# Media attention by head parity in 64-row tiles, keys and values without zeros, and a new order of stages

## The chip, the cores and the metric

The kernel runs on the 8 cores of one Trainium2 chip. The batch is cut over the cores: each has 4 of 32 sequences and does all four layers for them, without talking to another core. The time is the device time in microseconds of the slowest core; a version's time is the median of its runs.

A core has five engines with an instruction stream each: PE (TensorE, the matrix engine), ACT (ScalarE), DVE (VectorE), POOL (GpSimd) and SP (SyncE, which here only starts transfers). They wait for one another by semaphores. PE takes a stationary operand of up to 128 rows and 128 columns, streams a moving one past it, and writes sums into PSUM, which has eight banks of 128 rows and 512 f32 columns.

## What is computed

x has 32 sequences of 64 rows with 256 columns, the context 64 rows of 128 per sequence. Layer 0 attends to a memory with one head, layer 1 has causal self-attention, cross-attention to the context and a gated MLP with two sets of weights (a mask over the rows chooses between them). Layers 2 and 3, which the change touches, are alike: attention to the context ("media") with 16 heads of 64, and a feed-forward block:

```python
def media_layer(x, media, media_mask):                # x [S, 256], media [64, 128]
    q = layernorm(x, ln_q_g, ln_q_b) @ Wq * 64 ** -0.5    # [S, 1024]: 16 heads of 64
    k, v = split(media @ Wkv)                             # [64, 1024] each
    sim = einsum('bhid,bhjd->bhij', heads(q), heads(k))
    attn = softmax(where(media_mask, sim, -inf))
    out = einsum('bhij,bhjd->bhid', attn, heads(v))
    x = x + tanh(attn_gate) * (merge(out) @ Wo)
    h = gelu(layernorm(x, ln_ff_g, ln_ff_b) @ W1) @ W2    # 256 -> 1024 -> 256, erf form
    return x + tanh(ff_gate) * h
```

Keys and values come from the context alone, so they can be computed at any time after their weights are loaded.

## The kernel before

**Tiles and stages.** A core's four sequences are two tiles of 128 rows, g = 0 and 1, with two sequences each. Every engine has a function for each stage (`m_s(n, g, c)` on PE makes the scores of layer n, tile g, half c), and below the functions stands a list of their calls: that list, written out by hand for each engine, is the order of the work. An engine does its calls in that order alone, so a call that waits holds up all behind it. SP's list is fixed too. Matmuls on f32 operands are recorded as two passes each: an instruction of the program counts twice in the trace.

**Banks.** The table `BANK_USES` (line 114) names for each PSUM bank its uses in order, as (use, tile, readers). `fill` (L307) makes PE wait until the use before has been read, `full` makes a reader wait for PE, and `read` (L320) waits until a use has been read.

**Split weights.** The weights of layer 1's MLP and of layers 2 and 3 are used as the sum of two fp16 parts. A chunk of 512 columns gets its high part on ACT (`copy`, L887) or DVE (`w_high`, L1447) and its low part, chunk minus high part, on POOL (`w_low`, L1669). `mm3` then takes three fp16 matmuls for a product.

**Transfers of layer 3.** Its weights replace older ones. SP loads the key weights once the four key tiles of layer 2 (`k0.2`, `k1.2` of both tiles) are filled, the value weights after layer 0's gates (`z`), and the rest in four parts, after `dense`, `gu0`, `gu1` and `gu2` of layer 1 are filled for both tiles (L367 to L376). The high part of a chunk waits for its transfer.

**Keys and values of the media layers.** PE's `m_k` (L638) makes the keys of eight heads as four matmuls with 128 columns, `m_v` (L646) the values of eight heads as one with 512 columns. A pair of heads lies on the 128 rows of a key tile: head 2r on rows 0 to 63, head 2r + 1 on rows 64 to 127. ACT copies the keys into `KM`, whose layout has each head's keys in columns of their own and zeros on the rows of the other head:

```python
KM = tiles("km", [P, PR, NB, 2, S])
VM = tiles("vm", [P, NB, PR, 2 * HDM])
```

So one matmul with all 128 rows gives the scores of both heads of a pair (`m_s`, L670: a bias matmul for the mask, L675, and eight matmuls of 64 queries by 128 columns, L680). Half c of the scores is heads 8c to 8c + 7 and needs the keys and queries of that half only. `VM` is laid out likewise: the rows of one sequence's values, zeros on the rows of the other; `m_pv` (L687) has 16 matmuls of 128 rows to a half. Both layers share `KM` and `VM`, which POOL fills with zeros once (`setup_zeros`, L1647), and ACT's copies write the nonzero blocks only: two copies a key tile (64 rows by 512, L1044), four a value tile (64 rows by 256, L1052).

**Softmax.** `exps` and `normalise` treat half 0 by a shift on DVE (L1368), one exponential on ACT (L978), and sum, reciprocal and product on DVE; half 1 by a maximum on DVE, eight exponentials on ACT with the shift as bias and the sum as by-product (L973), and reciprocal and product (L1381) on DVE. PE then transposes the probabilities (`probs_T`, L523), ACT copies them, and `m_pv` multiplies them with the values. `m_wo` (L701) takes the result as high part (ACT) and low part (DVE, `m_at`, L1487).

**Norms.** A layer norm is statistics on DVE (L1250 to L1254), the root on POOL (`rsqrt`, L1638), the normalised rows on DVE (`m_rows`, L1453), two transposes on PE (L462), scale, shift and split on DVE (`scaled`, L1458).

**The order around the change.** Keys and values of layer 2 stand in layers 0 and 1; all eight key and value groups of layer 3 stand in layer 2, because `KM` and `VM` come free tile by tile there. In layer 1, POOL's spread of the cross keys (L337, `l1_cspread`) feeds the cross scores (L576), and gate-and-up (`l1_gu`, L612, 48 matmuls a block) follows the third norm, for which `l1_rows`, `l1_x3T` on ACT scale and transpose.

## Time and profile before

| | us |
|---|---|
| median of 3 runs (lowest, highest) | 183.84 (183.28, 184.59) |
| the profiled execution, its own time | 183.09 |
| its span on core 7, the slowest | 181.2 |
| spans of the eight cores | 178.7 to 181.2 |
| busy on core 7: PE | 159.1 (88%) |
| ACT | 120.2 (66%) |
| DVE | 119.4 (66%) |
| POOL | 83.4 (46%) |
| PE's share of the chain that ended last | 66% |

The span reaches from the first instruction of a core to its last; the execution's own time has some 1.9 us more. Busy times are means over stages with different limits, so the table only says that PE is the fullest engine. Which wait ends last in a stage is read from the timeline and the windows. In the trace, names stand without tile numbers: `k` is a media query or an fp16 activation as well as a key tile of layer 1 (they share memory), `km` and `vm` are media keys and values, `e` a softmax half, `pT` transposed probabilities or normalised rows, `at` an attention output, `cT` the context, `wA`, `wB` and `w0` weights.

### The profile page before, as it was taken

The numbers are of one execution on the slowest core, as the hardware profiler recorded it, in microseconds if no ns is written. First come the engines' busy times: TensorE is split into PE (matmuls) and PEld (weight loads), VectorE is DVE, ScalarE is ACT, GpSimd is POOL, SyncE is SP. The second block draws the span as 40 slices with busy tenths as digits, with TensorE's granted clock in tenths as the row PEclk, the third lists the DMA queues.
The fourth block names the chain that finished last, engine by engine and source line by source line (L and its number), as shares of the span: only waits on it lengthen the run. The fifth ranks groups of instructions, "written<-read, shape, count | busy, mean of one in ns | idle before, by whom it ended". The sixth has DMA issues, their size and how long they took to land.

```text
span 181.2 us, 4571 instructions; the slowest of 8 cores (178.7 to 181.2 us)
## 1 busy us (share of the span) xinstructions
PE 159.1 (88%) x1770; PEld 126.5 (70%) x1770; DVE 119.4 (66%) x265; ACT 120.2 (66%) x359; POOL 83.4 (46%) x83
## 2 busy tenths in 40 slices
PE   0999979999759855988999999999999998989793
PEld 0767966755426423976696789879888886868793
DVE  0072389998977535949869687856577596667641
ACT  2233786697768968857832299999678758863440
POOL 8920278517662887566992328705603302012100
PEclk9999999999996995799999999999999999999999
DMA  5999999999730350000028500000000000000001
GB/s 99 251 290 302 352 334 325 331 338 329 260 109 0 119 233 0 5 0 0 4 86 274 224 4 0 4 2 4 0 4 0 4 0 0 4 4 0 4 0 58
DMA packets 4408, 19.73 MB, mean 109 GB/s; under 512 B 610, under 2 KB 1956, under 8 KB 2852
## 3 DMA queue, kind: packets, MB, share of 16 engines
q1 hardware_dynamic: 4388, 19.46, 33.1%
q8 instruction: 14, 0.23, 0.5%
q14 instruction: 6, 0.05, 0.1%
HBM read 19.19 MB, written 0.26 MB: 107 GB/s over the span
## 4 chain that ended last, share of the span: by engine, by line
PE 66%; DVE 11%; ACT 10%; issue 6%; POOL 3%; DMA 2%; POOLq 0%; SPq 0%; ACTq 0%; DVEq 0%
PE bank_A L386 14%; PE bank_B L386 14%; PE bank_D L386 13%; PE bank_C L386 12%; ACT e L973 6%; DVE e L1381 2%; DMA w<-in_w_mem 2%; POOL wA L1672 2%; PE bank_A L680 2%; DVE wA L1449 1%; PE bank_B L680 1%; PE bank_C L680 1%; DVE mx L1364 1%; DVE y L1334 1%; PE bank_D L523 1%
## 5 line engine op out<-in xcount | busy, mean ns | idle before, releaser
L1672 POOL TENSOR_TENSOR wA<-wA 128x512 f16<-128x512 f32 x33 | 40.2, 1227 | 23.8 <-ACT wA L887 17.4
L1672 POOL TENSOR_TENSOR wB<-wB 128x512 f16<-128x512 f32 x16 | 18.9, 1188 | 18.2 <-ACT wB L887 18.2
L1638 POOL TENSOR_TENSOR stats<-stats,neghalf 128x1 f32<-128x1 f32 x16 | 9.3, 578 | 26.8 <-DVE stats L1254 22.7
L1381 DVE TENSOR_TENSOR e<-e,mx 128x512 f32<-128x512 f32 x16 | 14.4, 903 | 0.6
L1449 DVE CAST wA<-wA 128x512 f16<-128x512 f32 x17 | 10.5, 637 | 3.9 <-POOL wA L1672 3.7
L887 ACT ACTIVATE wA<-wA 128x512 f16<-128x512 f32 x16 | 10.0, 632 | 1.9 <-DMA wA<-in_w 1.6
L887 ACT ACTIVATE wB<-wB 128x512 f16<-128x512 f32 x16 | 9.8, 631 | 0.2
L386 PEld LDWEIGHTS bank_B<-k,wA 128*128 128x128 f16 x84 | 6.5, 118 | 3.3 <-issue 3.3
L386 PE MATMUL bank_C<-wA,at 128*128 128x256 f16 x72 | 8.5, 272 | 0.2 <-DVE at L1492 0.2
L386 PE MATMUL bank_B<-k,wA 128*128 128x128 f16 x84 | 6.8, 257 | 1.9 <-DVE k L1414 1.9
L1498 DVE TENSOR_TENSOR at<-e,at 128x512 f16<-128x512 f32 x8 | 5.5, 690 | 4.2 <-ACT at L1079 4.2
L386 PEld LDWEIGHTS bank_C<-wA,at 128*128 128x128 f16 x72 | 6.8, 98 | 1.3 <-issue 0.6
L1453 DVE TENSOR_SCALAR pT<-x,stats 128x256 f32<-128x256 f32 x8 | 4.1, 515 | 5.4 <-POOL stats L1638 5.4
L978 ACT ACTIVATE e<-e 128x512 f32<-128x512 f32 x8 | 5.1, 639 | 3.5 <-DVE e L1368 3.5
L1379 DVE RECIPROCAL mx<-mx 128x8 f32<-128x8 f32 x16 | 3.2, 202 | 6.2 <-ACT e L973 6.0
L973 ACT ACTIVATE e<-bank_A,mx 128x64 f32<-128x64 f32 x24 | 7.1, 326 | 0.1
L887 ACT ACTIVATE k<-bank_A 128x512 f32<-128x512 f32 (+1 forms) x5 | 2.9, 571 | 6.5 <-PE bank_A L386 6.5
L973 ACT ACTIVATE e<-bank_B,mx 128x64 f32<-128x64 f32 x24 | 7.1, 333 | 0.0
L386 PE MATMUL bank_A<-wA,y 128*128 128x256 f32 x24 | 5.9, 389 | 1.1 <-DVE y L1334 1.1
L386 PE MATMUL bank_A<-cT,w 128*128 128x128 f32 x8 | 2.3, 438 | 5.0 <-DMA w<-in_w_mem 5.0
L1305 DVE TENSOR_REDUCE mx<-bank_C 128x1 f32<-128x128 f32 x2 | 0.6, 292 | 8.9 <-PE bank_C L386 8.8
L887 ACT ACTIVATE vm<-bank_C 64x256 f32<-64x256 f32 x16 | 6.1, 378 | 0.2
(324 smaller groups left out, 473.0 us busy)
## 6 DMA issues: line engine op xcount, KB each, us to landing
wB<-in_w SPq DMA_DIRECT2D x5, 1024.0 KB, 31.5
wA<-in_w SPq DMA_DIRECT2D x4, 1024.0 KB, 12.1
wA<-in_w SPq DMA_DIRECT2D x2, 1536.0 KB, 11.3
wA<-in_w SPq DMA_DIRECT2D x1, 1792.0 KB, 27.6
wA<-in_w SPq DMA_DIRECT2D x2, 512.0 KB, 9.9
wA<-in_w SPq DMA_DIRECT2D x1, 768.0 KB, 21.5
w<-in_w_gate SPq DMA_DIRECT2D x1, 512.0 KB, 5.7
wB<-in_w SPq DMA_DIRECT2D x1, 512.0 KB, 4.0
```

The lines of the kernel that those rows point to most:

```text
L386: last = nc.tensor.matmul(out_ap, lhsT, rhs, start=start and i == 0, stop=stop and i == len(terms) - 1)
L680: last = nc.tensor.matmul(ps[of_sequence(b), j * P:(j + 1) * P], Q[g][:, r, of_sequence(b)], KM[g][:, r, b].rearrange("p a s -> p (a s)"), ...
L887: return nc.scalar.activation(dst, src, ACT.Copy, scale=scale)
L973: last = nc.scalar.activation(e[c][g][:, own], ps[:, own], ACT.Exp, bias=mx[c][g][:, 0, h:h + 1], accum_out=mx[c][g][:, 1, h:h + 1])
L978: nc.scalar.activation(e[c][g][:], e[c][g][:], ACT.Exp).then_inc(a[g]["exp"], 1)
L1379: nc.vector.reciprocal(mx[c][g][:, 0, :], mx[c][g][:, 1, :]).then_inc(a[g]["rinv"], 1)
L1381: nc.vector.tensor_tensor(heads(e[c][g][:]), heads(e[c][g][:]), mx[c][g][:, 0, :].unsqueeze(2).broadcast_to([P, NH // NC, S]), ALU.mult).t ...
L1449: nc.vector.tensor_copy(split_parts(n, i)[0], loaded_chunk(n, i)).then_inc(s_high[n], 1)
L1453: nc.vector.tensor_scalar(xn[g], x[g], stats[g][:, 6:7], stats[g][:, 9:10], ALU.subtract, ALU.mult).then_inc(sM[g]["xn"], 1)
L1498: nc.vector.tensor_tensor(lo, e[c][g][:], hi, ALU.subtract).then_inc(sM[g]["h"], 1)
L1638: nc.gpsimd.tensor_tensor(stats[g][:, 9:10], stats[g][:, col:col + 1], neghalf[:], ALU.pow).then_inc(sems["r"], 1)
L1672: nc.gpsimd.tensor_tensor(lo, loaded_chunk(n, i), hi, ALU.subtract).then_inc(s_split[n], 1)
```

## The change

**Keys and values.** Each of layers 2 and 3 gets key and value tiles of its own, without zeros. A key tile is the 128 rows by 512 columns that PE made, in one copy. `m_v` now makes four matmuls, each with a sequence's rows and every other head pair's values (256 columns), into the upper or lower 64 rows, and ACT copies them at once. The fills with zeros go, and those that stay (`VC`, `V1` of layer 1) move behind the second `l0_rsqrt`.

**Scores by parity.** `m_s(n, g, a)` makes the scores of the eight heads of parity a: 16 matmuls of 64 rows by 64 columns. It reads the key and query tiles of both halves. `m_pv(n, g, z)` makes the output of every other head pair (z) by 16 matmuls of 64 rows, and reads the values and transposed probabilities of both halves. `m_wo` takes its weight rows accordingly.

```diff
-        KM = tiles("km", [P, PR, NB, 2, S])
+        KM = {n: tiles(f"km{n}", [P, PR, NB, S]) for n in (2, 3)}
...
-        VM = tiles("vm", [P, NB, PR, 2 * HDM])
+        VM = {n: tiles(f"vm{n}", [P, NB, PR // 2, 2 * HDM]) for n in (2, 3)}
...
             def m_v(n, g, c):
...
-                mm(ps[:], [(cT[g], WV[n][:, c * 512:(c + 1) * 512])]).then_inc(done, 1)
+                w = WV[n][:, c * 512:(c + 1) * 512].rearrange("p (m x d) -> p m x d", x=2, d=2 * HDM)
+                for b in range(NB):
+                    for x_ in range(2):
+                        last = mm(ps[half(x_), b * D:(b + 1) * D].rearrange("p (m d) -> p m d", m=2),
+                                  [(cT[g][:, of_sequence(b)], w[:, :, x_, :])])
+                last.then_inc(done, 1)
...
-            def m_s(n, g, c):
-                ps, done = fill(pe, f"s{c}.{n}", g)
+            def m_s(n, g, a):
+
+                ps, done = fill(pe, f"s{a}.{n}", g)
                 pe.wait_ge(s_set["media"], 1)
-                read(pe, f"k{c}.{n}", g)
-                read(pe, f"q{c}.{n}", g)
+                for c in range(NC):
+                    read(pe, f"k{c}.{n}", g)
+                    read(pe, f"q{c}.{n}", g)
...
-                for j in range(NJ):
-                    r = c * NJ + j
+                for r in range(PR):
                     for b in range(NB):
-                        last = nc.tensor.matmul(ps[of_sequence(b), j * P:(j + 1) * P], Q[g][:, r, of_sequence(b)],
-                                                KM[g][:, r, b].rearrange("p a s -> p (a s)"), start=False, stop=j == NJ - 1)
+                        last = nc.tensor.matmul(ps[of_sequence(b), r * S:(r + 1) * S], Q[g][half(a), r, of_sequence(b)],
+                                                KM[n][g][half(a), r, b, :], start=False, stop=r == PR - 1)
                 last.then_inc(done, 1)
...
-            def m_pv(n, g, c):
-
-                ps, done = fill(pe, f"pv{c}.{n}", g)
-                read(pe, f"v{c}.{n}", g)
-                read(pe, f"t{c}.{n}", g)
-                for j in range(NJ):
-                    r = c * NJ + j
+            def m_pv(n, g, z):
+
+                ps, done = fill(pe, f"pv{z}.{n}", g)
+                for c in range(NC):
+                    read(pe, f"v{c}.{n}", g)
+                    read(pe, f"t{c}.{n}", g)
+                for m in range(PR // 2):
                     for b in range(NB):
+                        at = m * P + b * S
                         for a in range(2):
-                            own = slice(a * HDM, (a + 1) * HDM)
-                            at = j * P + b * S
-                            last = mm(ps[own, at:at + S], [(VM[g][:, b, r, own], probs(g, r, b))])
+                            last = mm(ps[half(a), at:at + S], [(VM[n][g][half(z), b, m, half(a)], PT[a][g][half(z), at:at + S])])
                 last.then_inc(done, 1)
...
-                last = mm3(ps[:, 0:D], [(parts(at16[g], m), split_weight(n, WM_O - WM_Q + m * D, D))
-                                        for m in range(c * NJ, (c + 1) * NJ)], start=c == 0, stop=c == NC - 1)
+                last = mm3(ps[:, 0:D], [(parts(at16[g], c * NJ + m), split_weight(n, WM_O - WM_Q + (2 * m + c) * D, D))
+                                        for m in range(NJ)], start=c == 0, stop=c == NC - 1)
...
             def m_k(n, g, c):
-                act.wait_ge(s_set["zeros"], 2)
                 ps, done = full(act, f"k{c}.{n}", g)
-                for a in range(2):
-                    own = slice(a * HDM, (a + 1) * HDM)
-                    last = copy(KM[g][own, c * NJ:(c + 1) * NJ, :, a, :], ps[own, :].rearrange("p (r b s) -> p r b s", b=NB, s=S))
-                last.then_inc(done, 1)
+                copy(KM[n][g][:, c * NJ:(c + 1) * NJ].rearrange("p r b s -> p (r b s)"), ps[:]).then_inc(done, 1)
 
             def m_v(n, g, c):
-                act.wait_ge(s_set["zeros"], 3)
                 ps, done = full(act, f"v{c}.{n}", g)
-                for b in range(NB):
-                    v = ps[of_sequence(b), :].rearrange("p (r a d) -> p r a d", a=2, d=HDM)
-                    for a in range(2):
-                        last = copy(VM[g][of_sequence(a), b, c * NJ:(c + 1) * NJ, a * HDM:(a + 1) * HDM], v[:, :, a, :])
-                last.then_inc(done, 1)
+                copy(VM[n][g][:, :, 2 * c:2 * c + 2, :], ps[:].rearrange("p (b m d) -> p b m d", b=NB, m=2)).then_inc(done, 1)
...
-                for buffers in (VC, KM, VM, V1):
+                for buffers in (VC, V1):
...
-            l1_cspread(1)
```

**Order.** `BANK_USES` is new throughout, and the lists of PE, ACT, DVE and POOL hold the same calls in a new order. As layer 3's keys and values have tiles of their own, they no longer wait for layer 2's: three groups, `m_k(3,1,0)`, `m_v(3,0,0)` and `m_k(3,0,1)`, stand ahead of layer 1's first gate-and-up; `m_k(3,0,0)` stands among the blocks of tile 0; `m_v(3,0,1)`, `m_k(3,1,1)` and `m_v(3,1,1)` stay in layer 2; `m_v(3,1,0)` goes into layer 3, ahead of its first value products. On ACT the last high part, `w_high(3, 15)`, moves behind tile 0's two gelus of layer 3.

PE, end of layer 1's attention, before: from the second half of tile 1's self-attention products (`pT1_1,v1_1`) by the value group of layer 2 (`wB,cT`) and the dense block (`wA,at_1`) to the transposes of tile 0's third norm (`cst,pT0_0`, four).

```order
L386 MATMUL bank_A0<-pT1_1,v1_1 32x64 x8
L386 MATMUL bank_C0<-wB,cT 128x512
L386 MATMUL bank_D1<-wA,at_1 128x512 x2
L523 MATMUL bank_A1<-cst,e0_0 128x128 x4
L523 MATMUL bank_B1<-cst,e1_0 128x128 x4
L594 MATMUL bank_D1<-pT0_0,vc_0 32x64 x8
L594 MATMUL bank_A1<-pT1_0,vc_0 32x64 x8
L386 MATMUL bank_B0<-wA,at_0 128x256
L462 MATMUL bank_A1<-cst,pT0_1 128x128 x2
L386 MATMUL bank_A0<-y_1,wA 128x128 x2
L471 MATMUL bank_D1<-cst,pT0_0 128x128 x4
```

And in the changed kernel, where `cT,wB` is a key group of layer 3 and `w0,cT` a value group:

```order
L383 MATMUL bank_D1<-pT1_1,v1_1 32x64 x8
L383 MATMUL bank_A1<-wA,at_1 128x512 x2
L520 MATMUL bank_B1<-cst,e0_0 128x128 x4
L383 MATMUL bank_B0<-cT,wB 128x128 x4
L520 MATMUL bank_C1<-cst,e1_0 128x128 x4
L591 MATMUL bank_A1<-pT0_0,vc_0 32x64 x8
L591 MATMUL bank_C1<-pT1_0,vc_0 32x64 x8
L459 MATMUL bank_B1<-cst,pT0_1 128x128 x2
L383 MATMUL bank_D1<-wA,at_0 128x256
L383 MATMUL bank_C1<-y_1,wA 128x128 x2
L383 MATMUL bank_D1<-w0,cT 64x256 x4
```

The dense block of tile 1 follows the products at once, a key group of layer 3 stands between the two transposes and a value group behind the cross queries of tile 1.

PE, from the end of layer 1's last down block (`wA,k1_1`) into layer 2, before: queries of tile 0 (`y_0,wB`), the mask's bias, scores (`km_0,k1_0`), key groups of layer 3 (`cT,wB`).

```order
L386 MATMUL bank_D1<-wA,k1_1 128x512 x12
L386 MATMUL bank_B1<-y_0,wB 128x128 x24
L386 MATMUL bank_D1<-wA,k1_1 128x512 x5
L675 MATMUL bank_B0<-media_bias,bf_masks 128x512
L680 MATMUL bank_B0<-km_0,k1_0 64x128 x8
L386 MATMUL bank_C1<-y_0,wB 128x128 x24
L386 MATMUL bank_A1<-cT,wB 128x128 x4
L462 MATMUL bank_D1<-cst,pT0_1 128x128 x2
L675 MATMUL bank_A0<-media_bias,bf_masks 128x512
L680 MATMUL bank_A0<-km_0,k1_0 64x128 x8
L386 MATMUL bank_C0<-cT,wB 128x128 x4
```

And in the changed kernel, with `w0,cT` a value group of layer 3:

```order
L383 MATMUL bank_C1<-wA,k1_1 128x512 x11
L383 MATMUL bank_A0<-y_0,wB 128x128 x24
L383 MATMUL bank_C1<-y_0,wB 128x128 x24
L680 MATMUL bank_C1<-media_bias,bf_masks 128x512
L684 MATMUL bank_C1<-km2_0,k1_0 64x64 x16
L459 MATMUL bank_A1<-cst,pT0_1 128x128 x2
L680 MATMUL bank_B1<-media_bias,bf_masks 128x512
L684 MATMUL bank_B1<-km2_0,k1_0 64x64 x16
L383 MATMUL bank_A0<-w0,cT 64x256 x4
L383 MATMUL bank_B0<-y_1,wB 128x128 x24
L383 MATMUL bank_C1<-y_1,wB 128x128 x24
```

The scores of either parity now come behind both query groups, and of the layer-3 groups that stood between them one value group is left.

POOL around the spread of tile 1's cross keys (`kcT`, 1024 columns), before, with the low parts of weights (`wA`, `wB`) and the root of tile 0's second norm (`stats`):

```order
L1672 TENSOR_TENSOR wA<-wA 128x512 x3
L332 TENSOR_TENSOR k_1<-kT,cst 128x512
L1672 TENSOR_TENSOR wA<-wA 128x512 x2
L1638 TENSOR_TENSOR stats<-stats,neghalf 128x1
L1672 TENSOR_TENSOR wA<-wA 128x512 x3
L332 TENSOR_TENSOR k_1<-kcT,cst 128x1024
L1672 TENSOR_TENSOR wA<-wA 128x512
L1672 TENSOR_TENSOR wB<-wB 128x512
```

And in the changed kernel:

```order
L329 TENSOR_TENSOR k_0<-kcT,cst 128x1024
L1666 TENSOR_TENSOR wA<-wA 128x512 x2
L329 TENSOR_TENSOR k_1<-kT,cst 128x512
L329 TENSOR_TENSOR k_1<-kcT,cst 128x1024
L1632 TENSOR_TENSOR stats<-stats,neghalf 128x1
L1666 TENSOR_TENSOR wA<-wA 128x512 x4
L1666 TENSOR_TENSOR wB<-wB 128x512
```

Tile 1's spread has moved ahead of tile 0's root and of the low parts behind it.

## Rows read from the trace of the kernel before

**Rows 1.** The cores: span and mean granted TensorE clock.

```profile
core 2: 179.3 us, clock 0.990
...
core 7: 181.2 us, clock 0.971
```

**Rows 2.** Windows: length; busy PE, PEld, DVE, ACT, POOL; PEclk, DMA share, GB/s.

```profile
24.00:70.35 46.35, 37.87 (x274) 23.96 (x275) 36.11 (x68) 36.04 (x126) 29.75 (x26) 0.94 0.67 224
70.35:95.93 25.58, 24.10 (x328) 21.16 (x329) 19.87 (x40) 16.66 (x49) 18.43 (x17) 0.91 0.08 23
95.93:141.21 45.28, 45.21 (x570) 37.26 (x568) 32.65 (x73) 35.44 (x93) 18.32 (x19) 1.00 0.13 48
141.21:178.55 37.34, 34.63 (x508) 29.95 (x505) 23.70 (x52) 21.73 (x62) 4.99 (x6) 1.00 0.02 5
```

**Rows 3.** The same view, two stretches around the clock's fall.

```profile
64.00:65.00 1.00, 0.00 (x0) 0.00 (x0) 0.00 (x0) 0.97 (x3) 0.97 (x2) 0.92 0.93 393
65.00:75.00 10.00, 8.77 (x60) 6.63 (x61) 6.76 (x12) 8.05 (x29) 7.61 (x7) 0.50 0.07 29
```

**Rows 4.** Timeline of PE, layer 1: start us, us, engine, line, instructions [idle].

```profile
55.81 1.13 PE L386 MATMUL bank_C<-wB,cT 128*128 128x512 f32 x2
56.77 1.88 PE L386 MATMUL bank_D<-wA,at 128*128 128x512 f32 x4
...
65.27 1.19 PE L386 MATMUL bank_A<-y,wA 128*128 128x128 f32 x4 [1.53 <-ACT y L940]
...
70.35 5.08 PE L386 MATMUL bank_B<-k,wA 128*128 128x128 f16 x48 [0.96 <-DVE k L1414]
75.27 2.84 PE L386 MATMUL bank_D<-k,wA 128*128 128x128 f16 x48
```

**Rows 5.** Timeline of DVE, softmax products of layer 1, tile 1.

```profile
49.01 0.69 DVE L1381 TENSOR_TENSOR e<-e,mx 128x512 f32<-128x512 f32 x1
...
51.31 2.37 DVE L1381 TENSOR_TENSOR e<-e,mx 128x512 f32<-128x512 f32 x1
```

**Rows 6.** Timeline of POOL, the cross-key spread of tile 1.

```profile
51.23 1.91 POOL L332 TENSOR_TENSOR k<-kcT,cst 128x1024 f32<-128x1024 f32 x1
```

**Rows 7.** Timeline of ACT before gate-and-up of layer 1.

```profile
67.87 0.63 ACT L887 ACTIVATE wA<-wA 128x512 f16<-128x512 f32 x1 [1.09 <-DMA wA<-in_w]
```

**Rows 8.** Timeline of SP's queue, the issue of layer 3's weight parts.

```profile
58.74 37.74 SPq L376 DMA_DIRECT2D wA<-in_w  x4
```

**Rows 9.** ACT's groups by form: operation, count | busy, mean ns | idle.

```profile
L887 ACT ACTIVATE vm<-bank_C 64x256 f32<-64x256 f32 x16 | 6.1, 379 | 0.2
...
L887 ACT ACTIVATE km<-bank_D 64x512 f32<-64x512 f32 x6 | 3.5, 590 | 0.1
L887 ACT ACTIVATE pT<-bank_A 128x512 f32<-128x512 f32 x5 | 3.1, 620 | 2.6 <-PE bank_A L523 2.6
```

**Rows 10.** Timeline of PE: self-attention scores (first, last of 16 rows); layer 2.

```profile
31.77 0.43 PE L513 MATMUL bank_C<-k,y 64*64 64x256 f32 x1
...
32.49 0.38 PE L513 MATMUL bank_D<-k,y 64*64 64x256 f32 x1
...
111.08 1.09 PE L680 MATMUL bank_C<-km,k 128*64 128x128 f32 x16
112.00 1.10 PE L386 MATMUL bank_A<-pT,vm 128*64 128x64 f32 x32
...
115.80 1.16 PE L386 MATMUL bank_B<-cT,wB 128*128 128x128 f32 x8
```

**Rows 11.** Timeline of DVE, from residual to normalised rows, start of layer 3.

```profile
141.41 0.49 DVE L1480 SCALAR_TENSOR_TENSOR x<-bank_A,gates,x 128x256 f32<-128x256 f32 x1 [0.52 <-PE bank_A L386]
...
143.43 0.41 DVE L1453 TENSOR_SCALAR pT<-x,stats 128x256 f32<-128x256 f32 x1 [0.66 <-POOL stats L1638]
```

**Rows 12.** Timeline of PE, two waits of layer 3.

```profile
152.11 0.38 PE L675 MATMUL bank_A<-media_bias,bf_masks 128*128 128x512 bf16 x1 [0.46 <-ACT k L887]
...
168.88 0.41 PE L462 MATMUL bank_A<-cst,pT 128*128 128x128 f32 x2 [1.28 <-DVE pT L1453]
```

373 lines of the change are left out of this document (187 added, 186 removed), and 47 rows, old and new, of the table BANK_USES.

## The prediction

> **What bounds the kernel now.** I read the page first and then the cores, since the time is that of the slowest of eight. Their spans go with the granted TensorE clock: core 7 has 0.971 and 181.2 us, core 2 has 0.990 and 179.3 us [rows 1]. So the clock is worth about 2 us between cores. The profiled execution took 183.09 us, 1.9 us more than core 7's span, and lies 0.75 us under the median of the three runs, 183.84 us. All sums are made on core 7 and then moved to the median.
>
> Next come the busy times by stage, cut where PE starts the first gate-and-up matmuls of layer 1 (70.35), ends the last (95.93), starts layer 3's queries (141.21) and ends the last matmul (178.55) [rows 2]. The third stretch, layer 2, is the one to look at: PE is busy 45.21 of 45.28 us. In the first PE has 8.5 us of idle time, in the second 1.5, in the fourth 2.7. By that view, work taken out of layer 2 pays in full and work put into layer 1's holes is free. Whether it does depends on what is late once PE is not, so I walked the new orders through these stretches, each instruction at its row's duration.
>
> The clock: PE did nothing from 64 to 65, the clock fell to 0.50 (1.2 of 2.4 GHz) and stayed there until 75 [rows 3]. The first gate-and-up block therefore took 5.08 us; the next, with the same 48 matmuls, 2.84 [rows 4].
>
> Last, the waits in layer 1: one softmax product on DVE took 2.37 us where its twin took 0.69 [rows 5]. It ended 0.54 us after POOL's spread of the cross keys, which ran beside it for 1.91 us [rows 6]. ACT waited 1.09 us for layer 3's first weights ahead of the copy that releases the gate-and-up matmuls [rows 7]; SP had issued that transfer at 58.74, after the second dense block, and ACT got it 9.1 us later [rows 8].
>
> **The change part by part.** *Copies on ACT.* A value tile was four copies of 379 ns, now one of 128x512; a key tile two of some 590 ns, now one. One copy of that size takes 0.62 us [rows 9]. That is 8 x 0.9 + 8 x 0.57 = 11.8 us less of ACT. ACT is busy 36.0 of 46.35 us in the first stretch and never the fullest engine [rows 2], so this pays only where a copy stands ahead of something late.
>
> *POOL.* The zeros of keys and values go; they were filled while POOL waited for the first norm, so 0. The cross-key spread of tile 1 moves ahead of tile 0's second rsqrt, to about 43 to 45 us by my walk, and that rsqrt, behind it in POOL's queue, is ready no later than now. The product of 51.31 then meets at most a weight split of 1.2 us: between 0 and 1.7 us gained, I take 1.1.
>
> *Matmuls.* Scores now are 16 of 64x64 on 64 rows instead of 8 with 128 columns on all rows, in one bank. No row shows 64-row tiles of 64 columns. Nearest, where a row counts an f32 matmul twice: 16 of 64 columns on 128 rows took 1.10 us, the 8 old ones 1.09. Four 64x64 tiles in alternation pass 8 x 256 columns in 1.10 us, twice the rate [rows 10]. So a stage costs between -0.55 and 0 us; I take 0, since within a stage all matmuls have one row half and only the column halves alternate, as now. Value products: the same. The value projection becomes four of 256 columns in two column halves for one of 512 (0.96 us from start to start [rows 4]): 0 to +0.15 each; +0.05.
>
> The Trainium skill speaks for the lower end: "TensorEngine Tiling (Array Packing)", sections Theoretical Speedup and Key Properties, has up to twice the speed for a contraction of 64 or less, as tiles work independently. By that the sum would be some 4 us lower; it is a rival below.
>
> *Layer 1, to 70.35.* A value tile of layer 2 no longer stands between the value product and the dense block (0.96 us), the lock above is shorter (1.1), and tile 0's dense block no longer follows a value projection and its four copies (1.0). The sum is 3.1 us. The added keys and values of layer 3 (two groups before the second cross scores and one before gate-and-up; a key group is 1.16 us in its row [rows 10], of which I take 1.0 as its place in the queue, the rest lying under the next stage) lie in waits: for the softmax of the second half, for the normalised rows (1.53 [rows 4]), and for the copy behind the DMA. Their weights are there: SP loads them once layer 2's last key tile is filled, now ahead of the first scores, and nothing but the rest of the same queue is before them. That DMA is late next: its issue moves with the dense block by some 2.6 us, and its 9.1 us stay. I get gate-and-up at 67.5: -2.8. Ends: -4 (nothing late next) and 0 (another POOL operation takes the lock's place, the rest waits for the DMA).
>
> *Gate-and-up of layer 1, 70.35 to 95.93.* PE is now about three quarters busy from 52 to 67.5, and its longest hole is 1.5 us, just ahead of gate-and-up. If the clock stays at 2.4 GHz there, 5.08 - 2.84 = 2.2 us go. Key tile 0 of layer 3 adds 0.95, and stands where PE waits for tile 1's copies, in the 1.5 us of idle time [rows 2], of which I find 0.3 left. I take -2.2 + 0.95 - 1.2 = -2.4; the ends are -3.7 (all idle time and the clock's price go, the key tile is free) and +1.0 (neither goes).
>
> *Layer 2, 95.93 to 141.21.* Out go three key groups and two value groups, 3 x 1.0 + 2 x 0.95 = 4.9 us of a full PE. Against that, the waits that I find:
> - A parity's scores need both query groups. The second group's copy (0.6 us and its signals) now has nothing beside it on PE: 0.8.
> - The first transpose needs the softmax of the half, which ACT reaches after the eight exponentials of the other half and a weight copy: 1.0.
> - The second norm of tile 0: residual to normalised rows is 2.4 us on DVE and POOL [rows 11], and was covered by keys and values of layer 3: 1.0.
> - Hidden blocks: the low parts on DVE, the last weight split on POOL and tile 1's norm were covered by three value groups: 0.5 + 0.45 + 0.4 + 0.3.
> - At the start DVE is behind by one gate product, as the last down block comes before the queries: 1.0.
> These are 5.45, plus 0.25 of small ones: the stretch gets 0.8 us longer. Ends: -4.9, all else hidden, and +2.5, if each softmax product meets a split on POOL as at 51.31.
>
> *Layer 3, 141.21 to 178.55.* One value group enters (0.95) and does lie in a wait. Scores need both query groups: the second scores of a tile started without that now, with one wait of 0.46 [rows 12]. The value products need both transposed halves, and ACT copies the second only after the eight exponentials of the other tile: by my walk they start 2.4 us later in the stage than now. The second tile's norm is late as before (1.28 [rows 12]), now 0.95. The last weight split stands behind two gelus, so the first tile's second product can't fill that wait any more. By my walk the end is 39.4 us after the begin instead of 37.3: +2.1. Ends: 0 and +3.5.
>
> Sum: -2.8 - 2.4 + 0.8 + 2.1 = -2.3 us on 183.09, or 180.8; at the median 181.5 us, 1.3% less. A measurement of this kernel can tell about 1% (1.84 us) from no change.
>
> **The rivals.**
> *The clock falls all the same.* For it: it fell on core 7 after one idle microsecond [rows 3], and a hole of 1.5 us remains at the same place; one core of eight is enough. Against: the 12 us before that hole are fuller. Then the 2.2 us stay: 183.7.
>
> *The waits of layers 2 and 3 are longer (slower).* The mechanism is one chain: query copy, scores of both groups, eight exponentials, product, transposed copy, and the value product last. In layer 3 nothing else stands beside it on PE, and each of the eight softmax products of both layers can meet a weight split on POOL of 1.2 us, since ACT now makes the copies that feed those splits between its exponentials. If each product loses half a split on the path, it is 181.5 + 8 x 0.6 = 186.3; it decides for slower once layers 2 and 3 together lose over 7.1 us instead of 2.9. For it: 2.37 us against 0.69 [rows 5]. Against: ACT has 11.8 us less to do, and most splits come at the same stages as now.
>
> *PE stays the bound in layer 2.* If the new order hides those waits, as the full PE of [rows 2] suggests it did before, 4.9 us come out instead of 0.8 going in: 181.5 - 5.7 = 175.8; half of that, 178.6. Against it stand the rows by which the fillers covered the norms.
>
> *Four tiles at once.* If consecutive stages of both row halves overlap, layer 2's eight stages lose 8 x 0.55 = 4.4 us: 177.1. Against: matmuls leave in order, and one stage holds one row half.
>
> **How the numbers follow.** Forecast 0.40, clock 0.22, slower chain 0.20, PE-bound 0.13, four tiles 0.05. About two thirds of the forecast's own spread (180.2 to 183.0) lies under 182.0. Faster by over 1%: 0.40 x 0.65 + 0.13 + 0.05 and a tenth of the clock's case, 0.46. Slower by over 1% (over 185.7): three quarters of the slower chain and a tenth of the clock's case, 0.17. Within: 0.37. The range leaves out about half of the PE-bound and four-tile cases below and half of the slower chain above: 177.5 to 186.0.
>
> **What would show it.** Right: gate-and-up starts near 67.5 and takes 2.7 us; the product after tile 1's second scores is under 1.5 us; score stages are as long as now; in layer 2 PE idles 4 to 6 us, mostly before scores, transposes and norms; layer 3 takes over 38.5 us. Wrong: a clock of 0.50 after 60 us; layer 2 with PE full and under 42 us; score stages near 0.55 us; or layer 1 no earlier at gate-and-up.

## The result and the profile after

The changed kernel takes 185.96 us (median of 14 runs, 184.69 to 187.99) where the kernel before took 183.24 beside it: a ratio of 1.0147, 95% interval 1.0116 to 1.0179. It is slower by 1.5%, and the forecast was 1.3% less. Times are medians of all executions, while ratios, here and below, leave out single long ones, so the two can differ. The profiled execution took 187.70 us, more than the median, because one core was late from the start, as the cores show (span, granted clock):

```profile
core 3: 183.0 us, clock 0.972
core 4: 179.9 us, clock 1.000
...
core 6: 185.9 us, clock 0.991
```

Before, the longest spans belonged to the lowest clocks [rows 1]. Now the longest one, core 6's, has the same clock as three shorter ones, so something that this column does not show costs it some 5 us. Core 4 kept a clock of 1.000. Its windows, cut as those of before [rows 2] (length; busy PE, PEld, DVE, ACT, POOL; clock, DMA share, GB/s):

```profile
23.89:66.70 42.81, 38.37 (x319) 26.43 (x319) 33.16 (x70) 32.90 (x124) 31.60 (x30) 1.00 0.71 241
66.70:89.83 23.13, 22.43 (x336) 19.79 (x337) 16.45 (x38) 15.39 (x44) 15.33 (x15) 1.00 0.13 34
89.83:136.66 46.83, 41.58 (x616) 33.56 (x614) 34.41 (x73) 27.80 (x74) 20.24 (x20) 1.00 0.13 42
136.66:177.20 40.54, 35.58 (x579) 30.66 (x578) 24.24 (x52) 21.97 (x61) 6.25 (x7) 1.00 0.02 5
```

The first two stretches got shorter, the last two longer. In layer 2 PE did 45.21 us of work in 45.28 before; now it does 41.58 in 46.83: 3.6 us less work, and 5.25 us of waits. For all cores, a stage is taken from its first matmul to the first of the next in PE's timeline; only gate-and-up ends with its own last matmul, as in [rows 2], so the rest of the down blocks counts to layer 2. Medians of the eight cores:

| stage | before | after | difference | forecast |
|---|---|---|---|---|
| layer 0, from the first matmul | 19.41 | 20.86 (18.74 to 24.35) | +1.45 | no term |
| layer 1, to gate-and-up | 46.16 | 42.81 | -3.35 | -2.8 |
| gate-and-up | 24.61 | 23.13 | -1.48 | -2.4 |
| layer 2 | 45.63 | 48.47 (46.83 on two cores) | +2.84 | +0.8 |
| layer 3 | 37.34 | 40.52 | +3.18 | +2.1 |
| sum | | | +2.64 | -2.3 |

The sum agrees with the medians of the runs (185.96 - 183.24 = +2.72).

**Layer 0.** PE's timeline of core 6 (start us, us, engine, line, instructions, idle before):

```profile
5.04 1.06 PE L383 MATMUL bank_C<-w,cT 128*128 128x256 f32 x2
...
9.60 1.19 PE L383 MATMUL bank_C<-bias_row,ones_row 1*128 1x256 f32 x2 [0.73 <-DMA w<-in_w_gate]
10.71 2.07 PE L383 MATMUL bank_C<-w,xT 128*128 128x256 f32 x4
...
16.86 2.07 PE L383 MATMUL bank_D<-w,xT 128*128 128x256 f32 x4
...
22.00 0.60 PE L383 MATMUL bank_B<-k,pT 128*128 128x256 f32 x2
```

Two passes of 256 columns take 1.06 us at 5.04 and 0.60 at 22.00, four take 2.07 at 10.71 and at 16.86 where core 4 has 1.13: until about 20 us everything runs at half rate. Every core starts so; on core 4 it has ended by 9.9. What precedes the long stretch is a wait of 0.73 us for the gate's weights. On cores 0, 3 and 5 the fall itself is on record: the rate had doubled after 7 us, and behind waits of 1.46, 1.62 and 1.43 us for the same weights the clock was at its lower level until about 14. Core 0:

```profile
10.60:13.80 3.20, 3.20 (x14) 2.75 (x13) 0.67 (x3) 0.28 (x1) 0.00 (x0) 0.50 1.08 327
```

But core 2 waits 0.87 us and keeps the full rate, and core 1, with no such wait, has half rate until 14.5 and 20.87 us in all, so the wait is not the whole cause. The new order puts `l0_gate_x(1)`, which needs them, right behind the first scores; before, both scores stood ahead of it.

**The clock in layer 2.** Core 2, the second norm of tile 0 and the first feed-forward blocks, and the window around them:

```profile
118.44 0.41 PE L459 MATMUL bank_B<-cst,pT 128*128 128x128 f32 x2 [1.56 <-DVE pT L1447]
...
121.86 2.64 PE L383 MATMUL bank_B<-y,wB 128*128 128x128 f16 x24 [1.17 <-DVE y L1460]
124.29 3.33 PE L383 MATMUL bank_A<-wB,at 128*128 128x256 f16 x24
```

```profile
122.00:126.00 4.00, 4.00 (x35) 3.61 (x34) 1.35 (x3) 3.08 (x5) 1.08 (x1) 0.58 0.00 0
```

PE waits 1.56 us and again 1.17; then 24 matmuls take 2.64 us at a granted clock of 0.58 (its lower level, 1.2 GHz, for most of the window). On core 4, with the same waits, the clock holds:

```profile
121.52 1.50 PE L383 MATMUL bank_B<-y,wB 128*128 128x128 f16 x24 [1.17 <-DVE y L1460]
122.85 2.78 PE L383 MATMUL bank_A<-wB,at 128*128 128x256 f16 x24
```

Six of eight cores lose 1.5 to 2.1 us so. In layer 1 the clock falls no more: the first gate-and-up block takes 2.84 us where [rows 4] had 5.08.

**Layer 3.** Core 4, the waits of PE, and ACT's copies that two of them wait for:

```profile
140.53 0.38 PE L680 MATMUL bank_D<-media_bias,bf_masks 128*128 128x512 bf16 x1 [0.80 <-ACT k L890]
140.83 1.15 PE L684 MATMUL bank_D<-km,k 64*64 64x64 f32 x32
...
146.95 0.38 PE L680 MATMUL bank_C<-media_bias,bf_masks 128*128 128x512 bf16 x1 [0.78 <-ACT k L890]
...
150.84 1.08 PE L383 MATMUL bank_B<-w,cT 128*64 128x256 f32 x8
152.66 0.97 PE L383 MATMUL bank_C<-pT,vm 64*64 64x64 f32 x26 [0.74 <-ACT pT L890]
```

```profile
146.21 0.60 ACT L890 ACTIVATE k<-bank_C 128x512 f32<-128x512 f32 x1 [1.61 <-PE bank_C L383]
...
149.52 0.34 ACT L976 ACTIVATE e<-bank_C,mx 128x64 f32<-128x64 f32 x1
...
151.84 0.68 ACT L890 ACTIVATE pT<-bank_A 128x512 f32<-128x512 f32 x1
```

Each tile's scores wait 0.8 us for the second query copy. The value products wait, behind a value group of 1.08, for the second transposed half, which ACT copies only after the eight exponentials of the other tile (149.52 to 151.84). They start 16.00 us into the layer, against 12.85 before: these 3.15 us are nearly the whole +3.18. Before, on core 7, whose layer 3 begins at 141.21 [rows 2], they had no wait:

```profile
154.06 1.15 PE L386 MATMUL bank_A<-pT,vm 128*64 128x64 f32 x32
```

A score stage takes 1.15 us in 64-row tiles, 1.09 before [rows 10].

### The profile page after: what moved, and what is told of

Its sections match the earlier page's. It is cut to its first block, busy times and chain, and to the rows that moved or that the text cites. A ratio compares the mean times of both kernels' runs of the same rounds, so it can differ in the third digit from the quotient of the medians.

```text
span 185.9 us, 4886 instructions; the slowest of 8 cores (179.9 to 185.9 us)
## 1 busy us (share of the span) xinstructions
PE 162.6 (87%) x1946; PEld 129.3 (70%) x1946; DVE 116.0 (62%) x265; ACT 107.1 (58%) x327; POOL 76.4 (41%) x79
## 4 chain that ended last, share of the span: by engine, by line
PE 52%; DVE 20%; ACT 16%; issue 5%; DMA 3%; SPq 1%; POOL 1%; DVEq 0%; ACTq 0%
PE bank_C L383 12%; PE bank_D L383 12%; ACT e L976 9%; PE bank_B L383 9%; PE bank_A L383 8%; DMA w<-in_w_gate 3%; DVE mx L1358 3%; DVE y L1452 2%; DVE e L1362 1%; DVE y L1460 1%; ACT e L981 1%; SPq L349 1%; PE bank_D L684 1%; DVE pT L1447 1%; DVE e L1375 1%
## 5 line engine op out<-in xcount | busy, mean ns | idle before, releaser
L1632 POOL TENSOR_TENSOR stats<-stats,neghalf 128x1 f32<-128x1 f32 x16 | 9.2, 574 | 44.5 <-DVE stats L1248 41.4
L1375 DVE TENSOR_TENSOR e<-e,mx 128x512 f32<-128x512 f32 x16 | 12.0, 751 | 0.6
L890 ACT ACTIVATE k<-bank_C 128x512 f32<-128x512 f32 (+1 forms) x7 | 4.0, 570 | 13.0 <-PE bank_C L383 13.0
L383 PE MATMUL bank_D<-k,wA 128*128 128x128 f16 x132 | 7.9, 219 | 1.1 <-DVE k L1408 1.1
L383 PEld LDWEIGHTS bank_D<-k,wA 128*128 128x128 f16 x132 | 7.6, 98 | 1.6 <-issue 1.3
L383 PE MATMUL bank_C<-wA,k 128*128 128x512 f16 x34 | 8.3, 379 | 0.3 <-DVE k L1431 0.2
L976 ACT ACTIVATE e<-bank_C,mx 128x64 f32<-128x64 f32 x24 | 7.2, 342 | 1.9 <-DVE mx L1358 1.9
L976 ACT ACTIVATION_READ_ACCUMULATOR e<-bank_B,mx 128x1 f32 x32 | 7.2, 226 | 0.0
L1371 DVE TENSOR_REDUCE mx<-e 128x8 f32<-128x512 f32 x8 | 5.4, 680 | 2.2 <-ACT e L981 2.1
L383 PE MATMUL bank_A<-wB,at 128*128 128x256 f16 x48 | 5.9, 283 | 0.0
L383 PE MATMUL bank_C<-wA,y 128*128 128x256 f32 x24 | 5.7, 382 | 0.2 <-DVE y L1328 0.2
```

The costliest lines, as they stand in the source:

```text
L383: last = nc.tensor.matmul(out_ap, lhsT, rhs, start=start and i == 0, stop=stop and i == len(terms) - 1)
L890: return nc.scalar.activation(dst, src, ACT.Copy, scale=scale)
L976: last = nc.scalar.activation(e[c][g][:, own], ps[:, own], ACT.Exp, bias=mx[c][g][:, 0, h:h + 1], accum_out=mx[c][g][:, 1, h:h + 1])
L1371: nc.vector.tensor_reduce(mx[c][g][:, 1, :], heads(e[c][g][:]), AX.X, ALU.add).then_inc(a[g]["sum"], 1)
L1375: nc.vector.tensor_tensor(heads(e[c][g][:]), heads(e[c][g][:]), mx[c][g][:, 0, :].unsqueeze(2).broadcast_to([P, NH // NC, S]), ALU.mult).t ...
L1632: nc.gpsimd.tensor_tensor(stats[g][:, 9:10], stats[g][:, col:col + 1], neghalf[:], ALU.pow).then_inc(sems["r"], 1)
```

## The experiments

Ratios are to the kernel before on the same chip, with 95% intervals; the change itself stands at 1.0147. Where matmuls are added, nothing uses their results.

**Layer 0's old order in the changed kernel** (PE's list; ACT, DVE and the banks accordingly):

```diff
             l0_scores(0)
-            l0_gate_x(1)
-            l0_probs(0)
             l0_scores(1)
-            l0_read(0)
             l0_gate_x(0)
+            setup_shares(0)
+            l0_probs(0)
+            l0_probs(1)
+            l0_read(0)
+            setup_rope(0)
             l0_gate(0)
+            l0_gate_x(1)
...
```

> The changed kernel with layer 0 alone in the order of the kernel before (PE, ACT, DVE). Theory (late start): in the new order PE waits between its first stages, for the gate weights and for the second memory copy behind an exponential, and its first matmuls run at the lower clock for longer. Then from PE's first matmul to layer 1's first projections it is 19.0 to 19.8 us on every core again (18.7 to 24.4 in the changed kernel), everything behind it as in the changed kernel, and the ratio to the kernel before is 1.000 to 1.008 instead of 1.015. Rival (the spread of the cores at the start is that of their transfers, whatever the order): the stretch still differs by over 2 us between cores, and the ratio stays between 1.012 and 1.018.

184.48 us, 1.0057 [1.0025, 1.009]. Layer 0 takes 18.88 to 19.66 us on all cores, the rest is as in the change. Core 6 now:

```profile
4.78 1.06 PE L385 MATMUL bank_A<-w,cT 128*128 128x256 f32 x2
...
9.30 0.69 PE L385 MATMUL bank_B<-bias_row,ones_row 1*128 1x256 f32 x2
9.93 1.13 PE L385 MATMUL bank_B<-w,xT 128*128 128x256 f32 x4
```

With the second scores ahead of the gate there is no wait at 9.3 us, and the half rate has ended there. Over half of the loss was layer 0's order.

**Only the second scores ahead of the gate** (PE; on ACT `l0_memory(1)` ahead of `l0_exp(0)`, on DVE `l0_max(1)` behind `l0_max(0)`):

```diff
             l0_scores(0)
+            l0_scores(1)
             l0_gate_x(1)
             l0_probs(0)
-            l0_scores(1)
```

> The changed kernel with one pair of stages of layer 0 exchanged: tile 1's scores ahead of its gate matmuls, with the copy and the maximum that belong to them. Theory (PE's wait for the gate weights between its first stages is what keeps it at the lower clock): from PE's first matmul to layer 1's first projections 18.8 to 20.0 us on all cores, ratio 1.003 to 1.010. Rival (the other moves in layer 0 have their part): over 20.5 us on some cores, and a ratio of 1.010 or more.

187.05 us, 1.02 [1.014, 1.026]: no gain. Seven cores have 19.1 to 20.3 us in layer 0, but core 5 waited 0.82 us for the transfer of x and had half rate until about 15.4, 22.91 in all, and on two cores the clock fell in layer 3 (42.0). That one move does not repair layer 0. Over the profiles with the new order there (the change and four runs below that leave it alone) 14 of 40 cores had over 20.5 us in layer 0; over the eleven with the old order, the kernel before among them, 3 of 88. So the old order makes a long start rare and does not exclude it.

**Matmuls in the waits of layer 2** (four ahead of tile 0's second transposes, three ahead of the first feed-forward block):

```diff
-            def rows_T(use, g, ready, count):
+            def rows_T(use, g, ready, count, warm=0):
...
+                warm_pe(ps, g, warm)
...
+                warm_pe(ps, g, 3 if (n, g, c) == (2, 0, 0) else 0)
```

> The changed kernel with seven extra matmuls whose results are overwritten: four in PE's wait of 1.57 us before tile 0's second transposes of layer 2, three in the wait of 1.17 us behind them. Theory (these two waits let the clock fall): no granted clock of 0.50 in layer 2 on any core; from layer 2's first queries to layer 3's it is 42.3 to 42.8 us on all cores (42.4 on two cores, 44.0 to 44.6 on six in the changed kernel); the time goes down by 1.0 to 1.7 us, a ratio of 1.006 to 1.010. Rival (the clock falls at some place in each execution, as it did in layer 1 before): it falls elsewhere, and the ratio stays between 1.012 and 1.018.

184.71 us where the kernel before took 183.18: 1.008 by the medians, 1.0033 [1.0003, 1.0064] as a ratio. From its queries on, layer 2 takes 42.35 to 42.43 us on all eight cores, against 44.07 as median in the change and 42.4 on its two undisturbed cores; layer 0 keeps its spread (18.97 to 22.92), and in layer 3 the clock now fell on one core (42.05). Core 2:

```profile
117.53 0.44 PE L468 MATMUL bank_B<-cst,pT 128*128 128x128 f32 x2 [0.61 <-DVE pT L1457]
...
120.95 1.51 PE L386 MATMUL bank_B<-y,wB 128*128 128x128 f16 x24 [0.38 <-DVE y L1470]
122.30 2.78 PE L386 MATMUL bank_A<-wB,at 128*128 128x256 f16 x24
```

The norm is no earlier; only PE's idle time is cut to 0.61 and 0.38, and the blocks keep the full clock. So the fall is a cost of waiting on top of the wait.

**Both repairs**, the edits of the first and the third experiment together:

```diff
-            l0_gate_x(1)
...
+                warm_pe(ps, g, 3 if (n, g, c) == (2, 0, 0) else 0)
```

> The changed kernel with layer 0 in the order of before and the seven extra matmuls in layer 2's waits; layer 3 as in the changed kernel. Theory (the two causes add up): layer 0 takes 18.8 to 19.7 us, layer 2 from queries to queries 42.3 to 42.5, layer 3 40.5 on at least six cores, ratio 0.994 to 1.000. Rival (a clock that doesn't fall in layer 2 falls in layer 3): layer 3 takes 41.9 us or more on most cores, ratio 1.003 or more.

182.69 us, 0.9969 [0.9939, 1.0]. The two defects together cost 1.8%; without them the change is as fast as the kernel before. Layer 3 was 40.5 us on four cores, where at least six were expected, and 42.0 to 42.1 on four: the clock now fell there.

**Two more matmuls each in three waits of layer 3**, besides (`m_s` and `m_pv`):

```diff
+                        warm_pe(ps, g, 2 if (n, g, a) in ((3, 0, 0), (3, 1, 1)) else 0)
...
+                warm_pe(ps, g, 2 if (n, g, z) == (3, 0, 0) else 0)
```

> The kernel with two repairs and six more extra matmuls in three waits of layer 3, ahead of two score stages and of the first value products. Theory: layer 3 takes 40.4 to 40.7 us on all eight cores, ratio 0.988 to 0.997. Rival (the extra matmuls delay the scores and products behind them): layer 3 takes 40.9 us or more, and the ratio isn't below that of the two repairs.

183.26 us, 0.9971 [0.9933, 1.0009]: layer 3 takes 40.8 us on every core, at a clock of 0.998 to 1.000, but the added matmuls cost 0.3 themselves, so it lies between the two expectations. With its clock held on all cores the change comes out equal to the kernel before, whose own clock falls on all eight.

**The kernel before, with its own hole filled** (four matmuls ahead of tile 1's cross queries, two ahead of gate-and-up):

```diff
+                warm_pe(ps, g, 4 if g == 1 else 0)
...
+                warm_pe(ps, g, 2 if (g, c) == (0, 0) else 0)
```

> The kernel before with six extra matmuls whose results are overwritten: four in PE's wait of 1.53 us ahead of tile 1's cross queries, two in its wait of 0.96 us ahead of the first gate-and-up block. Theory (these waits let the clock fall in layer 1): no granted clock of 0.50 from 55 to 80 us, from the second dense block to gate-and-up 12.4 to 12.8 us and gate-and-up itself 23.0 to 24.0 us (24.6 at the median core before), ratio 0.985 to 0.995. Rival (it falls elsewhere instead): ratio 0.997 or more.

182.66 us, 0.9963 [0.9933, 0.9992], between the two expectations. Gate-and-up takes 23.4 to 23.7 us on five cores, 24.3 to 25.1 on three. So the gain that the forecast saw in gate-and-up comes with no parity at all, and with it the kernel before equals the repaired change.

That is the time of the slowest core, and on some cores the clock still falls. Cores whose clock held from layer 1's first projections to the last matmul can be compared directly: that stretch takes 151.9 us here (cores 0, 2 and 6) and 153.2 to 153.3 in the change with both repairs (cores 0, 3, 4 and 7). With the clock out of play, the change is some 1.3 us longer.

**Parity's waits alone, in the kernel before.** Both needs in layer 3 only:

```diff
-                read(pe, f"k{c}.{n}", g)
-                read(pe, f"q{c}.{n}", g)
+                for i in (range(NC) if n == 3 else (c,)):
+                    read(pe, f"k{i}.{n}", g)
+                    read(pe, f"q{i}.{n}", g)
...
-                read(pe, f"v{c}.{n}", g)
-                read(pe, f"t{c}.{n}", g)
+                for i in (range(NC) if n == 3 else (c,)):
+                    read(pe, f"v{i}.{n}", g)
+                    read(pe, f"t{i}.{n}", g)
```

> The kernel before, with nothing but two more waits in its layer 3: its scores wait for the keys and queries of both halves, its value products for the values and transposed probabilities of both halves, as the parity stages must. Theory (that need makes layer 3 longer by itself): layer 3 takes 38.2 to 39.4 us instead of 37.3, and the ratio is 1.004 to 1.011. Rival (the order of before hides it): 37.3 to 37.7 us, and 0.998 to 1.003.

188.69 us, 1.0286 [1.0243, 1.0329]; layer 3 takes 42.0 us on three cores and 42.9 to 43.1 on five. The direction was expected, the size was not. Then each need by itself, with the first or the second half of that edit:

> The kernel before, in which layer 3's score stages alone wait until both halves of their tile's queries are copied, as parity needs; products as before. Theory (the query copy behind the exponentials on ScalarE is the costly need): layer 3 takes 39.5 to 41.5 us instead of 37.3. Rival (the products' wait is the costly one): below 38.5 us here, and 40 or more with the products' wait alone.

186.45 us, 1.0206 [1.0162, 1.025]; layer 3: 40.33 us on six cores, 41.3 and 41.4 on the two whose clock fell.

> The kernel before, in which layer 3's value-product stages alone wait until both halves of their tile's transposed probabilities are copied, as parity needs; scores as before. Theory (this is the cheaper need): layer 3 takes 38.0 to 38.9 us instead of 37.3. Rival: 40 us or more.

184.56 us, 1.0092 [1.0055, 1.0128]; layer 3: 39.02 us on all cores, 0.1 us over the expected range. The three, in this order, at the waits that decide (cores 0, 0 and 1):

```profile
150.17 0.58 PE L676 MATMUL bank_C<-media_bias,bf_masks 128*128 128x512 bf16 x1 [2.29 <-ACT k L889]
150.68 1.98 PE L681 MATMUL bank_C<-km,k 128*64 128x128 f32 x16
...
156.51 1.15 PE L386 MATMUL bank_A<-pT,vm 128*64 128x64 f32 x32 [0.78 <-ACT pT L889]
```

```profile
150.24 0.38 PE L676 MATMUL bank_C<-media_bias,bf_masks 128*128 128x512 bf16 x1 [2.29 <-ACT k L888]
150.54 1.09 PE L681 MATMUL bank_C<-km,k 128*64 128x128 f32 x16
```

```profile
152.87 1.15 PE L386 MATMUL bank_A<-pT,vm 128*64 128x64 f32 x32 [0.78 <-ACT pT L888]
```

The scores' need costs 3.0 us (40.33 - 37.34), the products' 1.7, both 4.7: they add up to the 42.0 of the cores with a steady clock. The larger one is the second tile's query copy, which on ACT stands right behind the eight exponentials of the first tile: 2.29 us. In the changed kernel that wait is 0.78, and layer 3 takes 40.5 instead of 42.0. On the cores that were longer than that, the scores behind the 2.29 us ran at half rate (1.98 instead of 1.09).

**Parity in the old order** (the new functions and tiles, the stages in the order of before except for the moves that parity forces; against the kernel before, PE and then ACT):

```diff
-            m_s(2, 0, 0)
...
             m_k(3, 0, 0)
+            m_s(2, 0, 0)
...
-            m_pv(2, 0, 0)
...
+            m_pv(2, 0, 0)
             m_pv(2, 0, 1)
...
-            m_pv(2, 0, 0)
             m_pT(2, 0, 1)
+            m_pv(2, 0, 0)
```

> The new tiles, copies and parity stages in the order and banks of the kernel before; only tile 0's first scores of layer 2 go behind both query groups, its first value products behind both transposes, and one copy on ACT with them. Theory (the new order costs, not the parity): layer 0 takes 19.0 to 19.8 us, layers 1 and 2 are as before or up to 1 us shorter, layer 3, with no group of its own, is 37.5 to 38.7 us (37.3 before, 40.5 in the changed kernel), and the ratio is 0.994 to 1.006. Rival (the parity costs by itself, as its scores and products need both halves): layer 3 is over 39.5 us, and the ratio 1.010 or more.

203.31 us in the median and 199.47 at the lowest, 1.0914 [1.0854, 1.0973]. In the profiled execution, of 203.54 us, layer 2 takes 53.0 us and layer 3 44.6 in the median core. The new order is no extra: in the old one, moved only as far as it must be, parity costs 9%.

**The value group out of layer 3**, into another bank:

```diff
             m_pT(2, 1, 1)
+            m_v(3, 1, 0)
...
-            m_v(3, 1, 0)
             m_pv(3, 0, 0)
```

> The changed kernel with the value group that it does in layer 3 moved into layer 2's wait of 1.57 us. Theory (in layer 3 the group lies in the wait for the copy of the transposed half): layer 3 stays within 0.3 us of its 40.5 us; in layer 2 the wait is filled, the clock falls on fewer cores, and the ratio is 1.006 to 1.012. Rival (the group is on layer 3's path, as forecast with 0.95): layer 3 takes 39.4 to 39.8 us, and the ratio is 1.001 to 1.007.

186.92 us, 1.0164 [1.0119, 1.021], as slow as the change and against both expectations. On core 2, in layer 2 and then in layer 3:

```profile
121.98 2.67 PE L386 MATMUL bank_B<-y,wB 128*128 128x128 f16 x24 [1.70 <-DVE y L1463]
...
154.72 0.97 PE L386 MATMUL bank_C<-pT,vm 64*64 64x64 f32 x26 [1.74 <-ACT pT L893]
```

The products start no earlier: the wait of 0.74 became 1.74, so the group had lain in a wait. Without it the clock falls in layer 3 as well (41.6 to 42.1 us, 43.2 on core 6). In layer 2 the group shortened the wait that it fills from 1.56 to 0.55, but the next one grew from 1.17 to 1.70, and the clock still fell on six cores.

**ACT's copy ahead of the other tile's exponentials:**

```diff
-            m_s(3, 1, 1)
             m_pT(3, 0, 1)
+            m_s(3, 1, 1)
```

> The changed kernel with one exchange on ACT in layer 3: the copy of tile 0's second transposed half ahead of tile 1's eight exponentials. Theory (layer 3 is longer because its value products wait for that copy): they start 14.7 to 15.3 us after layer 3's first queries instead of 16.0, and layer 3 takes 39.3 to 39.9 us instead of 40.5; ratio 1.007 to 1.013. Rival (what the exponentials then lose comes back at tile 1's transposes): layer 3 stays at 40.2 to 40.8 us.

188.98 us, 1.0311 [1.0266, 1.0356]. Core 2:

```profile
157.94 1.08 PE L523 MATMUL bank_D<-cst,e 128*128 128x128 f32 x4 [2.49 <-DVE e L1378]
158.82 2.65 PE L386 MATMUL bank_D<-wA,at 128*128 128x256 f16 x12
```

The products of tile 0 start 15.2 us into the layer instead of 16.0 and need not wait any more; tile 1's transposes now wait 2.49 us for its softmax, and the clock falls behind them (layer 3: 41.9 to 43.6). In the two orders tried, ACT's order says which of the two tiles pays.

**All three: layer 0's order, the filled waits, the copy first:**

```diff
-            l0_gate_x(1)
...
+                warm_pe(ps, g, warm)
...
-            m_s(3, 1, 1)
             m_pT(3, 0, 1)
```

> Layer 0 in the order of before, the seven extra matmuls in layer 2's two waits, and the exchange on ACT in layer 3, together. Theory (three separate causes): layer 0 takes 18.9 to 19.7 us, layer 2 from queries to queries 42.3 to 42.8, layer 3 39.3 to 39.9, and the ratio is 0.985 to 0.995. Rival (a clock that doesn't fall in layer 2 falls later): one of these stretches is longer by 1 to 2 us on most cores, and the ratio is 0.996 or more.

188.66 us in the median and 185.15 at the lowest, 1.013 [1.0084, 1.0176]. Layer 3 takes 43.5 us in the median core: the copy's place takes back what the two repairs gave.

**Ten matmuls on a row of ones ahead of the first real one:**

```diff
+            pe.wait_ge(s_set["const"], 1)
+            for _ in range(10):
+                mm(bank["D1"][:, 0:P], [(ones_row[:], ones_row[:])])
             l0_memory(0)
```

> The changed kernel with ten small matmuls of a row of ones, whose results nothing reads, before PE's first matmul, while it waits for the first transfers. Theory (layer 0's length is set by when PE comes to the higher clock): from PE's first real matmul to layer 1's first projections 16.5 to 19.0 us on all cores (18.7 to 24.4 in the changed kernel), ratio 0.998 to 1.008. Rival (layer 0 waits for its transfers): the stretch stays as in the changed kernel, 18.7 to 24 us, and the ratio between 1.011 and 1.018.

185.90 us, 1.0123 [1.0094, 1.0153]: the time can't be told from that of the change itself. From the first real matmul, seven cores take 18.3 to 18.9 us in layer 0 and core 5 takes 20.6. But the ten are still running when the first transfers arrive: the first real matmul stands right behind them, at 5.6 us on every core, where it started at 3.4 to 5.1 in the changed kernel. So the stretch got shorter in part because it begins later, and the run tells little about a start with matmuls that are out of the way in time. Core 5:

```profile
2.72 2.98 PE L386 MATMUL bank_D<-ones_row 1*128 1x128 f32 x13
...
6.64 1.06 PE L386 MATMUL bank_C<-w,cT 128*128 128x256 f32 x2
...
15.12 0.60 PE L386 MATMUL bank_C<-k,pT 128*128 128x256 f32 x2
```

PE is recorded busy from 2.72 us on, and two passes of 256 columns still take 1.06 at 6.64, as on all cores; here the half rate ends near 14.7, on the other seven at 8.8 to 10.0, no earlier than without the ten. Whether other operands would end it was not tried.

**POOL's spread back to its old place, in the changed kernel:**

```diff
             l1_spread(1)
-            l1_cspread(1)
             l1_rsqrt(0, 1)
...
             w_low(1, 8)
+            l1_cspread(1)
```

> The changed kernel with one instruction moved back: GpSimd's copy of layer 1's spread memory for the second half stands behind the ninth low cast of the weights again, where the kernel before has it. Theory (this place is what makes layer 1's stretch shorter): from the dense product of layer 0 to that of layer 1 13.3 to 14.2 us instead of 12.46, gate-and-up starts 0.5 to 1.5 us later, ratio to the kernel before 1.018 to 1.025. Rival (another operation of GpSimd, or another engine, matters as much): the stretch stays at 12.8 us or less and the ratio as that of the change, 1.015.

188.94 us, 1.0345 [1.0305, 1.0386], above both expectations. The stretch from tile 0's dense block to tile 1's stayed at 12.46 us, against theory; the next one, to gate-and-up, grew from 13.0 to 14.5. DVE, POOL and PE on core 4:

```profile
53.42 2.13 DVE L1446 CAST wA<-wA 128x512 f16<-128x512 f32 x1
```

```profile
52.91 2.35 POOL L332 TENSOR_TENSOR k<-kcT,cst 128x1024 f32<-128x1024 f32 x1
```

```profile
57.47 0.63 PE L523 MATMUL bank_C<-cst,e 128*128 128x128 f32 x4 [1.75 <-DVE e L1378]
```

The spread caught another DVE operation than in [rows 5, 6]: a weight's high part of 0.41 us took 2.13 and ended 0.3 us after the spread, and the softmax product behind it made PE wait 1.75. Besides, on all cores but two the clock fell in layer 3 as well (42.0). So in the new order the move is worth 1.5 us in layer 1; where they show depends on what stands beside.

**The spread moved forward in the kernel before**, with the six matmuls:

```diff
             l1_spread(1)
+            l1_cspread(1)
...
             w_low(1, 8)
-            l1_cspread(1)
```

> The kernel before with GpSimd's copy of layer 1's spread memory for the second half moved right behind that for the first, and the six extra matmuls in layer 1's two waits (their results are used by nothing). Theory (the copy's place holds layer 1): dense product to dense product 12.6 to 13.4 us instead of 14.3 to 15.4, ratio 0.983 to 0.993. Rival (what layer 1 gains is lost again in front of gate-and-up, which waits for something else, such as layer 3's first weights): gate-and-up starts no earlier than with the six matmuls alone, ratio 0.994 to 0.999.

181.79 us, 0.9955 [0.9928, 0.9982]. This is the fastest of all, though not told apart from the six matmuls alone (0.9963). DVE and POOL on core 6:

```profile
41.17 2.39 DVE L332 TENSOR_TENSOR k<-kT,cst 128x512 f32<-128x512 f32 x1
...
52.02 0.69 DVE L1388 TENSOR_TENSOR e<-e,mx 128x512 f32<-128x512 f32 x1
```

```profile
40.93 2.09 POOL L332 TENSOR_TENSOR k<-kcT,cst 128x1024 f32<-128x1024 f32 x1
```

The product at 52.02 is back to 0.69 us, as forecast, but the spread now holds DVE's spread of the self-attention keys, 2.39 us instead of 0.68. From tile 0's dense block to tile 1's it takes 13.97 us instead of 14.29, on seven cores, and from tile 0's to gate-and-up 26.85 us in the median against 27.2 with the matmuls alone. PE's wait of 1.39 us for that product went, its wait for the normalised rows ahead of it grew from 0.36 to 1.34, and 0.3 us arrived: of the two expectations, the rival comes closer.

Not tried: the halves with zeros in the new order. So how much of the new order's gain in layer 1 needs the smaller tiles is open.

## Why the forecast had the wrong sign

Between the forecast sum of -2.3 us and the measured +2.64 lie 4.9 us: +1.45 from layer 0, +2.0 from layer 2, +1.1 from layer 3, +0.9 from gate-and-up, and -0.55 from layer 1. The prediction gave a time over 185.7 us a chance of 0.17.

**Layer 0: a step that is missing.** "I walked the new orders through these stretches" begins at 24.00 [rows 2]; the change moves layer 0's stages too, and they have no term, which costed them at nothing. They cost +1.45 us in the median core and up to 5 on one of eight, and the time is that of the slowest. The first experiment shows that this order is the cause. What in it lets the half rate last stays open: a wait for the gate's weights stands ahead of it on four of the five long cores, and not on the fifth.

**Layer 1, -2.8: measured -3.35, near for a reason that the sum did not have.** In the kernel before, the clock falls in this stretch as well. With it held there (the run with its hole filled, cores 0, 2 and 6) layer 1 takes 44.8 to 45.0 us, so some 2.1 us of the 3.35 are the new order's and the rest is the clock's: the total was near by luck. Of the terms, the lock of 1.1 us was of the right order (1.5 when the spread goes back), but not tied to the product that I named.

The Trainium skill says in "SBUF — State Buffer", section "SBUF: two separate sides", that GpSimd and VectorE hold one pair of ports as a lock for a whole instruction, and that VectorE needs it for two inputs from SBUF (against a GpSimd instruction that reads SBUF, as the spread does) or a fast mode. The traces agree: three different DVE operations ended 0.3 to 0.55 us after the spread, while in the changed kernel one that reads a PSUM bank took its usual 0.48 us within the spread's 1.91 (DVE and POOL, core 4):

```profile
43.15 0.48 DVE L1386 SCALAR_TENSOR_TENSOR x<-bank_B,shares,x 128x256 f32<-128x256 f32 x1 [0.98 <-PE bank_B L383]
```

```profile
42.85 1.91 POOL L329 TENSOR_TENSOR k<-kcT,cst 128x1024 f32<-128x1024 f32 x1 [1.56 <-ACT vc L890]
```

**Gate-and-up, -2.4: right mechanism, right on core 7 (25.73 to 23.13), too large in the median (-1.48).** The sum was made on core 7 alone, where the fall lay on the first gate-and-up block; on the other cores of the kernel before it lay in part or wholly ahead of it, and gate-and-up took 24.3 to 25.3 us.

**Layer 2, +0.8: the waits were there, what follows them was missed.** PE idles 5.25 us, within the forecast 4 to 6, and the stretch is 1.2 us longer where the clock holds. The norm of tile 0 costs 1.56, not 1.0, and the wait of 1.17 behind it, for the scaled rows, stood in no term. What failed is the next step: the rival "the clock falls all the same" looked for a fall only where there had been one, ahead of gate-and-up. The two waits in layer 2, one of which I had listed myself, are longer than the idle microsecond of [rows 3], and they made the clock fall there on six cores, +1.5 to +2.1 us. The filled waits show it.

The Trainium skill has the mechanism in "TensorE: Matmul & The Clock Gate", section "HAM oscillation — how this bites in real kernels": in a loop whose waits for data are longer than its work, the clock falls over the wait and the next piece of work starts slowly. Its example has waits of some 3 to 5 us. The trace shows the same on six cores behind waits of 1.56 and 1.17 us, so here shorter ones were enough; two cores with the same waits kept a clock of 1.00 in this stretch.

**Layer 3, +2.1: right mechanism, mis-sized.** Measured +3.18. The late start of the products was put at 2.4 us and is 3.15. The two single-wait runs show which need was priced too low, in the old order: the scores' need, for which I had only one wait of 0.46 us to go by [rows 12], is the larger one (3.0 us). How the 0.75 us that are missing split in the new order is not shown.

**The rivals.** "The waits of layers 2 and 3 are longer" had the right chain, and layers 2 and 3 together lost 6.0 us of the 7.1 at which it was to decide for slower, but its price, half a weight split on each softmax product, did not come. DVE's products of both layers on core 4 (count | busy, mean ns | idle) were even shorter than before, 783 ns against 882:

```profile
L1375 DVE TENSOR_TENSOR e<-e,mx 128x512 f32<-128x512 f32 x8 | 6.3, 783 | 0.3
```

"PE stays the bound" falls with 5.25 us of idle time in layer 2, "four tiles at once" with 1.15 us a score stage.

**The balance.** Without layer 0's order and without the clock's fall in layer 2, the forecast's own stretches give -3.35 - 1.48 + 1.2 + 3.18 = -0.45 us, and the run with both repairs is at 0.9969. So the change earns in layer 1 and its gate-and-up what it loses in layers 2 and 3, and the 1.5% are the two side effects. But part of what it earns is clock that the kernel before had lost: between cores whose clock held, 151.9 us against 153.2 to 153.3, parity and the new order cost some 1.3 us.

## What to carry to other kernels

Walk a new order from the first instruction, the stages that the change's title doesn't name included: here the start, not the attention, cost over half of the loss. When work is taken out of a full PE, price each wait that appears twice, once as a wait and once as a possible fall of the clock behind it, wherever it stands. When a gain is a clock that no longer falls, try first whether a few matmuls in the old kernel's wait give it too: here they did. And before a data layout is chosen that makes a stage need two producers instead of one, ask what stands between the two on the producing engine: the added `read`s of the score stages alone cost 3.0 us in layer 3 of the old order.

## What the hardware showed that was not expected

- The first matmuls take twice their time at a granted clock shown as 1.00: the column told nothing of the start, as the trace has no record of this clock before 20.1 us on core 6 and before 9.3 on core 4. On core 6 of the changed kernel the stretch with the doubled times was full of work:

```profile
9.60:20.35 10.75, 10.75 (x29) 7.29 (x29) 2.69 (x13) 2.03 (x8) 0.00 (x0) 1.00 0.99 318
```

- Matmuls that nothing needs can be worth their time: four and three of them in two waits of layer 2 gave back the 1.5 to 2.1 us that six cores had lost.
- A POOL operation of some 2 us held a DVE operation on SBUF that ran beside it in three places, until 0.3 to 0.55 us after its own end. Moved in the kernel before, it met another one.
